# The order of three passes over a tile: the low part of the matrix last

## The chip, the cores and the metric

The kernel runs on one core of a Trainium2 chip. The metric is the device time of one execution in microseconds (us); lower is better. A core has TensorE (matmuls; its weight loads are shown as an engine of their own, PEld), VectorE (DVE), ScalarE (ACT), GpSimd (POOL) and SyncE (SP), which here only issues DMAs. Each engine works through its own list of instructions in order; semaphores tie the lists together.

## The reference

Four graph layers follow each other on 4096 nodes with 128 features. Each layer starts with a layer norm and a relu and adds its result to x. All of them multiply the same dense 4096 x 4096 matrix `adj` (or its transpose) by a 4096 x 128 operand:

```python
support_t = adj @ xt                                # layer 0, "ball"
neigh1 = adj @ x;  neigh2 = adj @ x1                # layer 1, "swish", twice
X_in = A_norm @ X @ W_in;  X_out = A_norm_T @ X @ W_out   # layer 2, rows and columns
z = d * (A @ (d * x)) @ W1 + b1                     # layer 3, "embed"
S = top4(exp(-dist(z, z) / 2));  out = lap(S + A, x) @ W2 + b2
```

All arithmetic is in float32. Each multiplication by the matrix is followed by a mix with a 128 x 128 weight and by pointwise work, norms and sums, different in each layer.

## The kernel before, in words

The matrix has 64 MB and doesn't stay on the core, so it is streamed anew for each multiplication. A sweep is one multiplication for one half of the output's columns: 32 tiles of 128 x 2048 (1 MB each), and for each tile an operand block of 128 x 128 as weights. `SWEEPS` lists 14; the first 12, numbered 0 to 11, are the half-sweeps that this text is about. Sweeps 12 and 13 run differently, behind a search for the four nearest nodes. The result of a sweep grows in four PSUM banks (512 columns each); even and odd sweeps use different halves of PSUM.

Most tiles are multiplied as two parts. The high part is the tile rounded to the type fp32r, the low part is what rounding left over. The operand is split likewise, in groups of four blocks. A tile then takes three passes of four matmuls: operand high by tile low, operand high by tile high, operand low by tile high. Each of the 12 matmuls loads its weights anew. Some tiles, named in `WHOLE` (22 in the 12 sweeps), are multiplied in one pass in full float32 instead, which the profile shows as eight matmuls.

A split tile passes through these hands, in this order:

- SyncE (`load`, issue at L572) loads it into one of four `raw` buffers. It waits until the low part of the tile four loads earlier is made (`lo_ready`), as that work reads `raw` last. Five tiles stay on the core in `kept` buffers.
- ScalarE (`hi_part`, L731 with a sum or L734 without) writes the high part into one of four `hi` buffers, when the tile that used it before is multiplied (`tile_done`).
- VectorE (`lo_part`, L985) writes the low part, `raw` less `hi`, into one of two `lo` buffers, again when its earlier user is multiplied.
- TensorE (`products`, matmuls at L1524) waits for the operand's low part (`sx_lo`), the high part (`hi_ready`) and the low part (`lo_ready`), then runs the three passes, and signals `tile_done` with the last matmul.

The operand's split is done by ScalarE (L877) and VectorE (L1238), once for four tiles. When a sweep is finished, its epilogue (the mix on TensorE, pointwise work on ScalarE and VectorE, sums, norms) is woven into the first 16 tiles of the next sweep: table `WHEN` says behind which tile each step of it stands in each engine's list. These 16 tiles are written out ("peeled"); the other 16 run as two rounds of a loop over eight tiles. The order in each engine's list is fixed when the program is built.

Of the kernel before, what the change touches and what calls it, by code (L numbers as in the profile page):

```python
# [23 lines left out]
BODY = 8  # L24
# [201 lines left out]
def graph_layers(nc, x, adj, adj_t, w_ball_t, b_ball, w_swish, b_swish, w_in, w_out, w_embed, b_embed,  # L226
# [16 lines left out]
    for n, (h, t) in enumerate(LOADED):  # L243
        s = LAST + h
# [7 lines left out]
    hi_no, lo_no, sx_no, hi_tile, lo_tile, sx_end = {}, {}, {}, [], [], []  # L252
# [14 lines left out]
    with ExitStack() as ctx:  # L267
# [3 lines left out]
        def sem(name):  # L271
            return ctx.enter_context(nc.semaphore(name))
# [108 lines left out]
        lo_ready = sem("lo_ready")  # L381
# [26 lines left out]
        def wait(eng, who, e, name):  # L408

            if at[who, e, name] > 0:  # L410
                eng.wait_ge(step[who], at[who, e, name])
# [31 lines left out]
        def wait_operand(eng, s, g):  # L443

            half = g // (NG // 2)
            if s < 2:
                wait(eng, "v", 0, f"out_{g % (NG // 2)}{half}")
                return
            e = OPERAND_OF[s - s % 2] + half + 2
            who, name = OPERAND[KINDS[e]]  # L450
            wait(eng, who, e, name)
# [5 lines left out]
        def wait_tile(eng, s, t, i=0):  # L457

            if (s, t) in last_no:
                eng.wait_ge(raw_in[last_slot[s, t]], 16 * last_no[s, t])  # L460
            elif (s, t) not in ring_no:
                eng.wait_ge(kept_in[SWEEPS[s][1], t], 16)
            else:
                r = ring_no[s, t]
                eng.wait_ge(raw_in[r % RAW], 16 * (r // RAW + 1) + 16 * (BODY // RAW) * i)

        def loaded(s, t):
            if (s, t) in last_no:
                return raw[:, last_slot[s, t], :]
            if (s, t) not in ring_no:  # L470
                return kept_tiles[SWEEPS[s][1], t][:, :]
            return raw[:, ring_no[s, t] % RAW, :]
# [899 lines left out]
        def _(pe):  # L1372
# [84 lines left out]
            def epilogue(e):  # L1457
                kind, half = KINDS[e], e % 2
                if kind == "none":
                    return  # L1460
                when = iter(WHEN[kind, half]["p"])
                yield next(when)
                for q in range(4):
                    mix_quarter(e, q)
                if kind == "embed":
                    yield next(when)
                    wait(pe, "a", e, "z_sq")
                    flat_squares(half)
                    yield next(when)
                    pe.wait_ge(sq_lo, half + 1)  # L1470
                    turn(half, range(HK))
# [24 lines left out]
            for s, (mat, half, src, kind) in enumerate(SWEEPS):  # L1496
                if s >= LAST:
                    break
                if s == 1:
                    wait(pe, "v", 0, "out_31")  # L1500
                if s >= 2:
                    who, name = PSUM_READ[KINDS[s]]
                    wait(pe, who, s, name)

                def products(t, i=0):
                    if t in WHOLE[s]:
                        wait_operand(pe, s, t // GROUP)
                        wait_tile(pe, s, t)
                        if s in SUMMED:
                            pe.wait_ge(hi_ready, hi_no[s, t] + 1)  # L1510
                        parts = ((operand[src][:, t, :], loaded(s, t)),)
                    else:
                        n = sx_no[s, t // GROUP]
                        pe.wait_ge(sx_lo, n + 1 + (BODY // GROUP) * i)
                        pe.wait_ge(hi_ready, hi_no[s, t] + 1 + BODY * i)
                        pe.wait_ge(lo_ready, lo_no[s, t] + 1 + BODY * i)
                        x_hi, x_lo = split_x[:, n % 2, t % GROUP, 0, :], split_x[:, n % 2, t % GROUP, 1, :]
                        tile_hi, tile_lo = hi[:, hi_no[s, t] % HI, :], lo[:, lo_no[s, t] % LO, :]
                        parts = ((x_hi, tile_lo), (x_hi, tile_hi), (x_lo, tile_hi))
                    for j, (w, tile) in enumerate(parts):  # L1520
                        for b in range(4):
                            if s == 0 and t == 0:
                                wait(pe, "v", 0, f"out_{b}0")
                            ins = nc.tensor.matmul(ps[:, 4 * half + b, :], w, tile[:, b * BANK:(b + 1) * BANK],  # L1524
                                                   start=(t == 0 and j == 0), stop=True, skip_group_check=True)
                    ins.then_inc(tile_done, 1)

                epi = Woven(epilogue(s + 1))
                for t in range(PEELED):
                    products(t)  # L1530
                    epi.after(t)
                epi.finish()
                with pe.Fori(0, LOOPS) as i:
                    for t in range(PEELED, PEELED + BODY):
                        products(t, i)
# [67 lines left out]
```

## Time and profile before

| | |
|---|---|
| median of 3 runs | 1679.19 us (1678.15 to 1679.98) |
| profiled execution | 1678.63 us, span 1676.8 us |
| TensorE busy | 1597.5 us, 95% of the span |
| VectorE busy | 1345.1 us, 80% |
| ScalarE busy | 1132.4 us, 68% |
| DMA | 461.05 MB, 275 GB/s in the mean |
| half-sweeps | from 56.18 us to about 1200 us of the span |

The span runs from the first to the last instruction of the profiled execution; the device time is a little longer. Matmuls are pipelined, and a busy TensorE need not be one at its pace: the pace of a stretch is read from the starts of its matmuls. "Idle before" in a row is the time that the engine stood still ahead of an instruction, with what ended it.

### The profile page before, as it was taken

To read this page: it belongs to the slowest core of one execution; us is meant where nothing else is said; L and a number is where in the kernel's file an instruction comes from. 1 tells how busy PE (TensorE), PEld (TensorE's weight loads), DVE (VectorE), ACT (ScalarE), POOL (GpSimd) and SP (SyncE) were. 2 spreads that over 40 slices of the span, in tenths; PEclk is the share of its full clock that TensorE was granted. 3 is DMA by queue.
4 is the path that set the end of the run, shared out by engine and by line. 5 is a ranking of instruction groups with operands and counts; after the bars stand their busy time and mean duration, and the time that the engine had idled before them with its cause. 6 is when DMAs were issued, how large, how long until landed. Compare 5 with 4: busy or idle time off the path is not lost.

```text
span 1676.8 us, 19187 instructions
## 1 busy us (share of the span) xinstructions
PE 1597.5 (95%) x6520; PEld 1175.4 (70%) x6520; DVE 1345.1 (80%) x1151; ACT 1132.4 (68%) x1312; POOL 357.4 (21%) x288
## 2 busy tenths in 40 slices
PE   4699998999999999999999999999998999999998
PEld 3377676778878787877778687777786666654454
DVE  6788888878888888888888888887789999981122
ACT  7878877777867878877767676767666555552222
POOL 4000000000000000000000000000018888887775
PEclk9799999999999999999999999999999999999999
DMA  5499896989889898999889796988500333229997
GB/s 193 171 374 361 296 381 221 357 320 353 326 326 372 290 387 298 380 326 369 333 311 372 289 374 257 367 313 320 203 1 26 107 107 101 69 72 362 345 328 240
DMA packets 76476, 461.05 MB, mean 275 GB/s; under 512 B 9392, under 2 KB 19056, under 8 KB 22128
## 3 DMA queue, kind: packets, MB, share of 16 engines
q1 hardware_dynamic: 72304, 451.67, 72.7%
q0 software_dynamic: 4096, 8.40, 1.6%
q8 instruction: 44, 0.72, 0.2%
q14 instruction: 32, 0.26, 0.0%
HBM read 455.80 MB, written 4.19 MB: 274 GB/s over the span
## 4 chain that ended last, share of the span: by engine, by line
PE 75%; DVE 12%; ACT 6%; POOL 3%; issue 2%; DMA 2%; ACTq 0%; DVEq 0%; SPq 0%
PE ps L1524 53%; PE ps L1452 12%; DVE lo L985 3%; DVE sm L1213 2%; PE ps L1383 2%; DVE sm L1208 2%; PE ps L1421 2%; PE ps L1423 2%; PE ps L1422 2%; ACT hi L734 2%; POOL work L1337 1%; DMA raw<-adj_t 1%; DVE res L1079 1%; ACT operand L652 1%; DVE sq_wide L941 1%
## 5 line engine op out<-in xcount | busy, mean ns | idle before, releaser
L985 DVE TENSOR_TENSOR lo<-raw,hi 128x2048 fp32r<-128x2048 f32 x345 | 789.4, 2291 | 142.9 <-PE ps L1524 109.7
L1524 PE MATMUL ps<-hi,split_x 128*128 128x512 f32 x2896 | 723.3, 392 | 0.0
L1524 PEld LDWEIGHTS ps<-hi,split_x 128*128 128x128 f32 x2896 | 547.2, 189 | 118.1
L734 ACT CAST hi<-raw 128x2048 fp32r<-128x2048 f32 x230 | 438.0, 1913 | 153.4 <-DMA raw<-adj_t 133.4
L1524 PE MATMUL ps<-lo,split_x 128*128 128x512 f32 x1448 | 407.5, 403 | 18.1 <-DVE lo L985 17.7
L1524 PEld LDWEIGHTS ps<-lo,split_x 128*128 128x128 f32 x1448 | 260.2, 189 | 107.9 <-issue 47.6
L731 ACT ACTIVATE hi<-raw 128x2048 fp32r<-128x2048 f32 x123 | 235.7, 1917 | 66.2 <-DMA raw<-adj 36.0
L1328 POOL TENSOR_TENSOR res<-res,bias_last 128x2048 f32<-128x2048 f32 x2 | 9.2, 4603 | 1175.5 <-DVE neg_sq L1256 1175.5
L1452 PE MATMUL ps<-raw,operand 128*128 128x512 f32 x480 | 213.5, 600 | 5.3 <-DMA raw<-adj_t 5.1
L1452 PEld LDWEIGHTS ps<-raw,operand 128*128 128x128 f32 x480 | 91.7, 193 | 112.8 <-issue 110.4
L1366 POOL DMA_INDIRECT operand<-rows,sm x128 | 122.4, 956 | 41.2 <-issue 38.4
L801 ACT ACTIVATE operand<-operand,near_w 128x128 f32<-128x128 f32 x128 | 40.9, 390 | 121.5 <-DMA operand<-rows,sm 121.5
L1421 PE MATMUL ps<-hi 128*128 128x512 f32 x256 | 112.4, 439 | 8.8 <-ACT operand L827 5.7
L1192 DVE TENSOR_TENSOR operand<-operand 128x256 f32<-128x256 f32 x32 | 13.6, 426 | 119.4 <-ACT operand L801 119.3
L1423 PE MATMUL ps<-hi 128*128 128x512 f32 x256 | 101.8, 398 | 0.0
L1422 PE MATMUL ps<-hi 128*128 128x512 f32 x256 | 101.3, 396 | 0.0
L827 ACT ACTIVATE work<-ps,neg_sq 128x1024 f32<-128x1024 f32 x44 | 48.9, 1116 | 37.8 <-PE ps L1423 26.7
L827 ACT ACTIVATE operand<-ps,neg_sq 128x1024 f32<-128x1024 f32 x44 | 48.4, 1115 | 38.4 <-PE ps L1423 20.6
L1524 PE MATMUL ps<-raw,operand 128*128 128x512 f32 x112 | 52.4, 617 | 22.2 <-DVE operand L1067 22.2
L1421 PEld LDWEIGHTS ps<-hi 128*128 128x128 f32 x256 | 48.7, 190 | 34.4 <-ACT operand L827 9.8
L1238 DVE TENSOR_TENSOR split_x<-operand,split_x 128x512 fp32r<-128x512 f32 x95 | 65.1, 685 | 0.3
L827 ACT ACTIVATE raw<-ps,neg_sq 128x1024 f32<-128x1024 f32 x40 | 44.6, 1117 | 29.6 <-PE ps L1423 17.2
(219 smaller groups left out, 1448.6 us busy)
## 6 DMA issues: line engine op xcount, KB each, us to landing
raw<-adj_t SPq DMA_DIRECT2D x355, 1024.0 KB, 5.2
raw<-adj SPq DMA_DIRECT2D x64, 1024.0 KB, 5.1
kept<-adj_t SPq DMA_DIRECT2D x5, 1024.0 KB, 9.4
operand<-rows,sm POOLq DMA_INDIRECT x128, 5.1
rows<-operand SPq DMA_DIRECT2D x7, 256.0 KB, 5.7
out<-res SPq DMA_DIRECT2D x7, 256.0 KB, 7.3
rows<-operand SPq DMA_DIRECT2D x1, 192.0 KB, 2.0
out<-res SPq DMA_DIRECT2D x1, 192.0 KB, 2.1
```

The costliest lines, as they stand in the source:

```text
L731: nc.scalar.activation(hi[:, n % HI, :], tile, ACT.Identity, accum_out=sums[:, half, bass.ds(t + BODY * i, 1)]).then_inc(hi_ready, 1)
L734: nc.scalar.copy(hi[:, n % HI, :], tile).then_inc(hi_ready, 1)
L801: ins = nc.scalar.activation(near_rows[:, r, t, :], near_rows[:, r, t, :], ACT.Copy, scale=near_w[:, k, t:t + 1])
L827: nc.scalar.activation(dist[k % DISTS][:, c * 2 * BANK:(c + 1) * 2 * BANK], pair(n).rearrange("p b n -> p (b n)"), ACT.Identity, bias=neg_ ...
L985: nc.vector.tensor_tensor(lo[:, n % LO, :], loaded(s, t), hi[:, n_hi % HI, :].bitcast(F32), ALU.subtract).then_inc(lo_ready, 1)
L1238: nc.vector.tensor_tensor(split_x[:, n % 2, :, 1, :], operand[src][:, bass.ds(GROUP * g + BODY * i, GROUP), :], split_x[:, n % 2, :, 0, :] ...
L1366: nc.gpsimd.indirect_dma_start(near_rows[:, k % NEAR, t, :], None, rows_dram, bass.IndirectOffsetOnAxis(ap=top_at[:, k, t:t + 1], axis=0)) ...
L1421: nc.tensor.matmul(bank, z_lo, zT[:, 0, cols], start=True, stop=False)
L1422: nc.tensor.matmul(bank, z_hi, zT[:, 1, cols], start=False, stop=False)
L1423: ins = nc.tensor.matmul(bank, z_hi, zT[:, 0, cols], start=False, stop=added_later(k, c))
L1452: ins = nc.tensor.matmul(ps[:, 4 * half + b, :], operand[src][:, t, :], loaded(s, t)[:, b * BANK:(b + 1) * BANK], start=(t == FIRST[half]) ...
L1524: ins = nc.tensor.matmul(ps[:, 4 * half + b, :], w, tile[:, b * BANK:(b + 1) * BANK], start=(t == 0 and j == 0), stop=True, skip_group_che ...
```

## The change

The three passes over a split tile change places: operand high by tile high comes first, operand low by tile high second, operand high by tile low last. The wait for the low part moves from the head of the tile to the place ahead of that last pass. Whole tiles have one pass, and nothing changes for them.

```diff
                         pe.wait_ge(sx_lo, n + 1 + (BODY // GROUP) * i)
                         pe.wait_ge(hi_ready, hi_no[s, t] + 1 + BODY * i)
-                        pe.wait_ge(lo_ready, lo_no[s, t] + 1 + BODY * i)
                         x_hi, x_lo = split_x[:, n % 2, t % GROUP, 0, :], split_x[:, n % 2, t % GROUP, 1, :]
                         tile_hi, tile_lo = hi[:, hi_no[s, t] % HI, :], lo[:, lo_no[s, t] % LO, :]
-                        parts = ((x_hi, tile_lo), (x_hi, tile_hi), (x_lo, tile_hi))
+                        parts = ((x_hi, tile_hi), (x_lo, tile_hi), (x_hi, tile_lo))
                     for j, (w, tile) in enumerate(parts):
+                        if j == 2:
+                            pe.wait_ge(lo_ready, lo_no[s, t] + 1 + BODY * i)
                         for b in range(4):
```

The matmuls of one pass, the signal `tile_done` behind the last matmul, and all other engines' lists stay as they are.

## Rows read from the trace of the kernel before

**Rows 1.** The page, part 4: chain that ended last, shares of the span by line.

```profile
PE ps L1524 53%; PE ps L1452 12%; DVE lo L985 3%; DVE sm L1213 2%; PE ps L1383 2%; DVE sm L1208 2%; PE ps L1421 2%; PE ps L1423 2%; PE ps L1422 2%; ACT hi L734 2%; POOL work L1337 1%; DMA raw<-adj_t 1%; DVE res L1079 1%; ACT operand L652 1%
```

**Rows 2.** List of waits, TensorE's and VectorE's: us in total, times, longest us.

```profile
PE ps L1524 <- DVE lo L985: 17.7, 17, 2.6
...
DVE lo L985 <- PE ps L1524: 113.9, 214, 3.7
```

**Rows 3.** Groups by line: shapes, count | busy us, mean ns | idle before, releasers.

```profile
L985 DVE TENSOR_TENSOR lo<-raw,hi 128x2048 fp32r<-128x2048 f32 x345 | 789.4, 2291 | 142.9 <-PE ps L1524 109.7 <-ACT hi L734 20.1 <-ACT hi L731 12.5
...
L1238 DVE TENSOR_TENSOR split_x<-operand,split_x 128x512 fp32r<-128x512 f32 x95 | 65.1, 685 | 0.3
```

**Rows 4.** Timeline of a steady stretch: start us, us, engine, line, operation [idle before].

```profile
414.85 2.29 DVE L985 TENSOR_TENSOR lo<-raw,hi 128x2048 fp32r<-128x2048 f32 x1 [0.43 <-PE ps L1524]
...
417.20 0.82 PEld L1524 LDWEIGHTS ps<-lo,split_x 128*128 128x128 f32 x4
...
417.38 1.07 PE L1524 MATMUL ps<-lo,split_x 128*128 128x512 f32 x4
...
418.28 1.98 PE L1524 MATMUL ps<-hi,split_x 128*128 128x512 f32 x8
...
420.10 1.10 PE L1524 MATMUL ps<-lo,split_x 128*128 128x512 f32 x4
```

**Rows 5.** The whole chain in order of time: start us, us, what.

```profile
352.65 3.57 PE ps L1383 x32
...
1290.68 3.43 PE ps L1452 x8
```

**Rows 6.** Windows, peeled parts: stretch length, busy PE PEld DVE ACT POOL, clock, DMA, GB/s.

```profile
150.05:205.52 55.47, 51.01 (x193) 35.58 (x193) 44.45 (x66) 51.57 (x66) 0.00 (x0) 0.97 0.80 302
249.61:305.46 55.85, 51.17 (x201) 38.07 (x200) 49.08 (x68) 45.07 (x47) 0.00 (x0) 0.94 0.68 244
...
627.64:680.88 53.24, 50.48 (x222) 39.56 (x221) 45.45 (x45) 46.14 (x61) 0.00 (x0) 0.97 0.85 315
724.86:775.62 50.76, 48.93 (x225) 38.64 (x225) 44.00 (x42) 35.87 (x40) 0.00 (x0) 1.00 0.91 329
...
sum 614.12, PE 596.65 PEld 451.79 DVE 518.54 ACT 470.90 POOL 0.00; mean PE 49.72 PEld 37.65 DVE 43.21 ACT 39.24 POOL 0.00
```

**Rows 7.** Timeline of TensorE at the first tiles.

```profile
56.18 10.03 PE L1524 MATMUL ps<-raw,operand 128*128 128x512 f32 x17 [22.21 <-DVE operand L1067]
```

**Rows 8.** Windows over the 12 loops, columns as in rows 6.

```profile
398.21:442.13 43.92, 43.92 (x193) 35.80 (x193) 38.74 (x20) 32.20 (x20) 0.00 (x0) 1.00 1.00 385
...
sum 527.02, PE 526.37 PEld 425.93 DVE 460.49 ACT 389.82 POOL 0.00; mean PE 43.86 PEld 35.49 DVE 38.37 ACT 32.49 POOL 0.00
```

**Rows 9.** Timelines of VectorE and TensorE in sweep 6.

```profile
654.64 4.49 DVE L985 TENSOR_TENSOR lo<-raw,hi 128x2048 fp32r<-128x2048 f32 x2
...
657.07 1.16 PE L1524 MATMUL ps<-lo,split_x 128*128 128x512 f32 x4 [2.04 <-DVE lo L985]
658.07 3.20 PE L1524 MATMUL ps<-hi,split_x 128*128 128x512 f32 x8
661.06 1.50 PE L1524 MATMUL ps<-lo,split_x 128*128 128x512 f32 x4
```

**Rows 10.** Timeline of TensorE in sweeps 1 and 2.

```profile
189.77 1.17 PE L1524 MATMUL ps<-lo,split_x 128*128 128x512 f32 x4 [2.63 <-DVE lo L985]
...
264.53 1.16 PE L1524 MATMUL ps<-lo,split_x 128*128 128x512 f32 x4 [1.93 <-DVE lo L985]
...
289.93 2.04 PE L1524 MATMUL ps<-lo,split_x 128*128 128x512 f32 x4 [2.56 <-DVE lo L985]
```

**Rows 11.** Timeline of TensorE in sweep 11.

```profile
1151.65 1.16 PE L1524 MATMUL ps<-lo,split_x 128*128 128x512 f32 x4 [1.82 <-DVE lo L985]
```

**Rows 12.** Timeline of ScalarE in a loop.

```profile
404.10 1.92 ACT L734 CAST hi<-raw 128x2048 fp32r<-128x2048 f32 x1 [1.17 <-DMA raw<-adj_t]
...
406.56 1.92 ACT L734 CAST hi<-raw 128x2048 fp32r<-128x2048 f32 x1 [0.55 <-DMA raw<-adj_t]
```

## The prediction

> **What bounds the kernel now.** I read the page first, then the waits, then the groups by line, then the timeline of a stretch without stalls, then windows by part, then the timelines of the worst stalls. The chain of waits puts 53% of the span on the matmul line of the half-sweeps, L1524 [rows 1]: TensorE sets the end there, not the loads and not VectorE. The list of waits shows what it stands still for: the low part of a tile (L985), 17 times, 17.7 us in all, longest 2.6 us; in return VectorE waits 113.9 us, 214 times, for TensorE's tiles [rows 2]. That pair is a ring: `lo` has two buffers, so the low part of tile t+2 cannot begin before tile t is finished. One low part costs 2.29 us and the split of four operand tiles 0.685 us [rows 3], so VectorE needs 2.29 + 0.685/4 = 2.46 us a tile.
>
> The steady stretch shows how tight the ring is [rows 4]. A tile starts at 417.38, its second group of eight matmuls at 418.28, the next tile at 420.10: 2.72 us a tile, 0.227 us a matmul, and eight of them 1.82 us. The low part that this tile needed began at 414.85, 0.43 us after VectorE fell idle, ended at 417.14, and the matmuls began 0.24 us behind it. From the end of one tile to the low part, through 2.29 us of work, back to TensorE, is thus as long as TensorE's own 2.72 us: there is no slack, any delay on VectorE reaches TensorE at once.
>
> **How much is lost.** The half-sweeps are 12 x 32 tiles: 362 in three passes, 22 whole. A whole tile takes 3.43 us; the 32 matmuls that mix a half's result take 3.57 us [rows 5], a set of 16 about half of it, 1.8 us. The 12 peeled parts (first 16 tiles of each sweep, with the epilogue of the sweep before woven in) last 614.12 us together [rows 6]. Without stalls they would need 170 x 2.72 + 22 x 3.43 + 9 x 3.57 + 3 x 1.8 = 575.4 us, so 38.7 us are lost. Of these 2.7 us belong to the first tiles, where 17 matmuls took 10.03 us and not 17 x 0.43 [rows 7] and no low part is used. 36.0 us are left. The loops behind them last 527.02 us [rows 8] for 191 tiles (the last one of sweep 11 lies outside); 191 x 2.72 = 519.5, so 7.5 us are lost in small delays, 0.04 us a tile. 43.5 us is therefore the most that the change can give.
>
> **The change, part by part.** It removes nothing: 12 matmuls and 12 weight loads a tile as before, the same three waits, the same signal at the tile's end. So buffers of `hi` and `lo` come free by the same rule. What moves is the wait for the low part: from the tile's start to behind eight matmuls, 1.82 us later. Queued behind it on TensorE are then only the four matmuls of the low pass; the weight load ahead of them is the one thing that can suffer (below).
>
> *Loops.* The low part now has 1.82 us of slack instead of none, against jitter of some tenths. I take the 7.5 us as gone but for 2 us that I allow for late loads, which a sweep with a head start meets sooner: 5.5 us.
>
> *Sweeps 1, 2, 6 and 7.* Their peeled parts last 55.47, 55.85, 53.24 and 50.76 us [rows 6]. Stall-free: 12 x 2.72 + 4 x 3.43 + 1.8 = 48.2; 14 x 2.72 + 2 x 3.43 + 1.8 = 46.7; 15 x 2.72 + 3.43 + 3.57 = 47.8; 16 x 2.72 + 3.57 = 47.1. Lost: 7.3, 9.1, 5.4, 3.7, together 25.5 us. Here VectorE itself is the bound: sums, scaled additions and statistics of the epilogue stand between two low parts. A reorder on TensorE makes none of that shorter. Following the engines' orders step by step, TensorE stands 1.82 us ahead of where it was as long as it runs on VectorE's heels, once in a stretch and not once a stall, as the next low part is ready when it was before. So 1.8 to 1.9 us in sweep 2, and 2.0 in sweep 7, where four tiles in a row are limited so. In sweep 6 more goes: the low part of tile 8 ends at 656.93 (two in 4.49 us from 654.64), TensorE had been idle 2.04 us and starts at 657.07; behind that its eight matmuls take 3.20 us and not 1.98: they ran at the lower of the clock's two levels, 1.2 GHz [rows 9]; the granted clock of the three parts is 0.97, 0.94 and 0.97 [rows 6]. With eight matmuls moved into the gap some 0.3 us of idling are left, the clock has no reason to fall, and 1.6 us come on top (1.2 here, 0.4 on the next four): 3.6 us with jitter. In sweep 1 the gap of 2.63 us [rows 10] starts after three whole tiles; VectorE's additions and statistics fill it, the new gap comes after the eight matmuls and is as long, so I keep the low clock there and count 2.2. Sum 1.9 + 2.0 + 3.6 + 2.2 = 9.7 us.
>
> *The other eight peeled parts* lose 36.0 - 25.5 = 10.5 us. Of TensorE's 17 waits only five are over 1.81 us: 2.63, 1.93 and 2.56 [rows 10], 2.04 [rows 9], and 1.82 in sweep 11 [rows 11]; only the last lies here, and the cover takes all of it but 0.3. Single stalls under 1.82 us vanish. About 0.1 us a sweep, where TensorE refills behind narrow matmuls, stays, and some for late loads: 8.7 us.
>
> Sum: 5.5 + 9.7 + 8.7 = 23.9; I take 23. The profiled execution took 1678.63 us (span 1676.8), so 1655.6; the median of the three runs is 1679.19, 0.56 above it: 1656 us. From the end of the half-sweeps on nothing changes, all of it starts earlier by the same amount. What is late next is the high part, hence the loads: a high part that had to wait for its load starts at 406.56 after one at 404.10 in a loop [rows 12], so loads can land 2.46 us apart, under TensorE's 2.72. But over a whole loop the window shows a DMA share of 1.00 at 385 GB/s in 43.92 us [rows 8], and 16 x 2.72 = 43.5 us would need a little more.
>
> **The weight load at the new wait.** At a satisfied wait the weights are in time: the loads for the tile at 417.38 began at 417.20, and that tile started exactly 2.72 us before the next [rows 4]. So a wait met long ahead costs nothing measurable; the two ends are 0 and 0.18 us (that lead lost) a tile, 362 times. I take 0, since the row is of the same kind of wait on the same engine. The Trainium skill, "TensorE: Matmul & The Clock Gate", Part 2, says that TensorE pulls weight loads ahead of matmuls in flight. By that rule a wait in mid-tile could stop the pull, which is the slower rival; by the row it does not when the signal has come.
>
> **Rivals.** (a) *Loads bind.* If 43.92 us is the shortest a loop can be, the loops give 12 x 0.25 = 3 us and not 5.5, and head starts of sweeps 1, 2, 6, 7 and of those with single stalls melt by half before the next sweep: 3 + 18.4/2 = 12 us, 1667. For it: share 1.00. Against: 2.46 us between two landings. (b) *More goes than the cover.* Where TensorE finishes earlier VectorE's 113.9 us of waiting shrink too, all falls of the clock vanish (0.03 x 55.5 + 0.06 x 55.9 + 0.03 x 53.2 = 6.6 us) and loads come earlier: 7.5 + 10.0 + 18.5 = 36 us, 1643. Against: the stalls sit in VectorE's own work. (c) *The wait only moves.* TensorE gains at the tile's start and stands at the third pass as long: 1678 +- 3. It decides where VectorE limits throughout; but it needs 2.46 us a tile against 2.72, and stretches of pure VectorE work are short. (d) *Slower:* the added stop in every tile breaks the pull-ahead of weights. A restart after a stall shows the price: the first four matmuls take 1.16 to 1.17 us [rows 9, 10, 11] against 1.07 [rows 4], 0.10 us. 362 x 0.10 = 36 us, less 23: 1692. It turns to slower from 23/362 = 0.064 us a tile on.
>
> **From cases to numbers.** Forecast 0.60 (own range 1648 to 1664), (a) 0.18, (b) 0.11, (c) 0.06, (d) 0.05. The range from 1643 to 1669 takes in (a) and part of (b) and leaves out (c), (d) and the far side of (b). 0.2% is 3.4 us, what a measurement of this kernel can tell from no change. Faster: forecast, (a), (b) and a little less for their edges, 0.88; within 0.2%: 0.07; slower: 0.05.
>
> **What would show it.** TensorE's waits for L985 fall from 17.7 us to 3 to 6 us, and they now stand before matmuls on `lo` that follow `hi`; loops last 43.5 to 43.8 us; sweep 6 has no low clock at tile 8, sweep 1 still has one; peeled parts of 1, 2, 6, 7 are shorter by 2.2, 1.9, 3.6 and 2.0; VectorE's waits for TensorE stay near 100 us. Wrong would be: tiles in a loop above 2.75 us (d), new waits of TensorE on `hi` of more than 5 us (a), a gain in sweep 1 or 2 over 3 us (b).

## The result, and the profile after

The changed kernel takes 1669.69 us (median of six executions, 1667.19 to 1673.06) beside 1679.26 us for the kernel before: a ratio of 0.9945, 95% interval 0.9931 to 0.9958. It is faster by some 9.6 us, where 23 were forecast, and 0.7 us beyond the upper end of the range. The profiled execution took 1671.8 us, its span is 1669.9; it is the one that the rows below come from. Ratios are made from the executions within 1.5% of a kernel's fastest, which leaves out four of the ten of e8 below.

The page, part 4, the chain that ended last by line:

```profile
PE ps L1525 36%; PE ps L1452 12%; DMA raw<-adj_t 8%; DVE lo L985 6%; DMA raw<-adj 4%; ACT hi L734 3%; DVE sm L1213 2%; PE ps L1383 2%; DVE sm L1208 2%; PE ps L1421 2%; PE ps L1423 2%; PE ps L1422 2%; ACT operand L652 1%; POOL work L1337 1%; ACT hi L731 1%
```

The matmul line, now L1525, fell from 53% [rows 1] to 36%, and the loads of the matrix rose from 1% to 12%. The list of waits says the same from the other side (us in total, times, longest):

```profile
ACT hi L734 <- DMA raw<-adj_t: 143.8, 133, 4.5
...
DVE lo L985 <- ACT hi L734: 55.1, 73, 1.9
DVE lo L985 <- PE ps L1525: 51.6, 97, 3.5
ACT hi L731 <- DMA raw<-adj: 46.1, 43, 3.3
DVE lo L985 <- ACT hi L731: 41.2, 42, 3.6
...
PE ps L1525 <- DVE lo L985: 12.4, 26, 2.6
...
PE ps L1525 <- ACT hi L731: 3.8, 6, 0.9
...
PE ps L1525 <- ACT hi L734: 1.0, 3, 0.6
```

VectorE's 113.9 us of waiting for TensorE [rows 2] have become 51.6, and its waiting for the high part, 20.1 + 13.6 us in the same list before, is now 55.1 + 41.2. VectorE stands behind ScalarE, and ScalarE behind the loads. TensorE's own wait for the low part fell only from 17.7 [rows 2] to 12.4 us.

Where did it go, by part of a sweep? The windows of the peeled parts (stretch, length, busy time of PE PEld DVE ACT POOL, granted clock, DMA share, GB/s); sweeps 1, 2, 6 and 7 and the sum:

```profile
148.08:201.07 52.99, 49.40 (x193) 34.42 (x192) 43.48 (x67) 50.41 (x66) 0.00 (x0) 1.00 0.84 316
245.55:299.78 54.23, 49.20 (x201) 35.41 (x199) 48.00 (x69) 44.72 (x47) 0.00 (x0) 1.00 0.71 259
...
620.19:672.25 52.06, 50.04 (x221) 38.18 (x220) 45.27 (x46) 46.27 (x61) 0.00 (x0) 1.00 0.88 330
719.92:768.31 48.39, 47.94 (x226) 39.22 (x225) 43.96 (x43) 35.15 (x40) 0.00 (x0) 1.00 0.95 343
...
sum 597.18, PE 586.10 PEld 451.56 DVE 514.12 ACT 469.41 POOL 0.00; mean PE 48.84 PEld 37.63 DVE 42.84 ACT 39.12 POOL 0.00
```

and the windows of the loops of sweeps 3 to 8, and the sum over all twelve:

```profile
393.12:436.64 43.52, 43.52 (x193) 36.04 (x192) 38.36 (x20) 32.21 (x20) 0.00 (x0) 1.00 1.00 382
483.75:527.27 43.52, 43.52 (x194) 36.04 (x193) 38.72 (x20) 32.70 (x20) 0.00 (x0) 1.00 1.00 388
575.83:620.19 44.36, 44.13 (x193) 35.83 (x192) 37.69 (x21) 30.66 (x21) 0.00 (x0) 1.00 0.96 363
672.25:719.92 47.67, 46.20 (x194) 35.05 (x193) 38.56 (x21) 34.10 (x37) 0.00 (x0) 1.00 0.95 352
768.31:818.75 50.44, 45.89 (x193) 35.42 (x192) 38.78 (x21) 34.95 (x36) 0.00 (x0) 1.00 0.89 340
866.59:910.11 43.52, 43.52 (x194) 36.04 (x193) 38.73 (x20) 32.38 (x20) 0.00 (x0) 1.00 1.00 389
...
sum 539.36, PE 530.33 PEld 427.35 DVE 461.08 ACT 389.46 POOL 0.00; mean PE 44.19 PEld 35.61 DVE 38.42 ACT 32.46 POOL 0.00
```

The peeled parts gave 614.12 [rows 6] - 597.18 = 16.9 us. The loops took 539.36 - 527.02 [rows 8] = 12.3 us back. Net these two give 4.6 of the 6.9 us by which the profiled span is shorter; 0.4 us come ahead of sweep 0, and the stretch behind the half-sweeps is 1.9 us shorter (477.6 and 479.5), though nothing in it was changed. It differs from run to run (476.1 us in the changed kernel's second profile, e0 below). The loops lose their time in an odd way: four (sweeps 0, 3, 4, 8) last 43.52 us, which is 16 x 2.72 to the last digit, while that of sweep 7 lasts 50.44. In that one the DMA engines are less busy (0.89) than in the four fast ones (0.98 to 1.00), and move fewer bytes in a second.

The chain in order of time shows what the slow loop of sweep 7 runs on (start us, us, what):

```profile
761.97 7.89 DMA raw<-adj
...
770.05 2.01 ACT hi L731 x2
...
772.17 2.30 DVE lo L985
...
774.65 7.90 DMA raw<-adj
...
782.74 2.01 ACT hi L731 x2
...
784.87 2.30 DVE lo L985
...
787.35 7.64 DMA raw<-adj
```

TensorE isn't in it. A load takes 7.9 us from issue to landing; 0.2 us later ScalarE makes the high part, then VectorE the low part, and with its end (774.47) the `raw` buffer is free and the load four tiles later is issued, 4.8 us after the landing. That is one round of a ring of four buffers: (7.9 + 4.8) / 4 = 3.17 us a tile, and 50.44 / 16 is 3.15. By the same sum the ring is slower than TensorE's 2.72 us as soon as a load takes over 4 x 2.72 - 4.8 = 6.1 us. In the loops of the kernel before the mean from issue to landing, over the loads that land in a loop, was 5.1 to 5.9 us, in the changed kernel's fast loops of sweeps 0, 3, 4 and 8 it is 5.2 to 6.0, in the others 6.4 to 7.6. The page's part 6 has the medians over all loads (issue, KB, us to landing), which were 5.2 and 5.1 us before:

```profile
raw<-adj_t SPq DMA_DIRECT2D x355, 1024.0 KB, 6.1
raw<-adj SPq DMA_DIRECT2D x64, 1024.0 KB, 7.1
```

### The profile page after: what moved, and what is told of

Read it like the earlier page. It is cut to its first block, busy times and chain, and to the rows that moved or that the text cites. A ratio compares the mean times of both kernels' runs of the same rounds, so it can differ in the third digit from the quotient of the medians.

```text
span 1669.9 us, 19168 instructions
## 1 busy us (share of the span) xinstructions
PE 1590.0 (95%) x6520; PEld 1175.6 (70%) x6520; DVE 1342.1 (80%) x1151; ACT 1131.2 (68%) x1312; POOL 357.6 (21%) x288
## 4 chain that ended last, share of the span: by engine, by line
PE 57%; DVE 15%; DMA 12%; ACT 8%; issue 4%; POOL 3%; SPq 0%; ACTq 0%; DVEq 0%
PE ps L1525 36%; PE ps L1452 12%; DMA raw<-adj_t 8%; DVE lo L985 6%; DMA raw<-adj 4%; ACT hi L734 3%; DVE sm L1213 2%; PE ps L1383 2%; DVE sm L1208 2%; PE ps L1421 2%; PE ps L1423 2%; PE ps L1422 2%; ACT operand L652 1%; POOL work L1337 1%; ACT hi L731 1%
## 5 line engine op out<-in xcount | busy, mean ns | idle before, releaser
L985 DVE TENSOR_TENSOR lo<-raw,hi 128x2048 fp32r<-128x2048 f32 x345 | 787.1, 2290 | 144.0 <-ACT hi L734 53.2
L1525 PE MATMUL ps<-hi,split_x 128*128 128x512 f32 x2896 | 726.8, 393 | 7.0 <-ACT hi L731 3.8
L1525 PEld LDWEIGHTS ps<-hi,split_x 128*128 128x128 f32 x2896 | 541.1, 188 | 134.5 <-issue 10.0
L1525 PE MATMUL ps<-lo,split_x 128*128 128x512 f32 x1448 | 392.9, 393 | 13.2 <-DVE lo L985 12.4
L1525 PEld LDWEIGHTS ps<-lo,split_x 128*128 128x128 f32 x1448 | 267.8, 188 | 84.8 <-DVE lo L985 31.4
L1366 POOL DMA_INDIRECT operand<-rows,sm x128 | 122.4, 956 | 41.2 <-issue 37.2
L1192 DVE TENSOR_TENSOR operand<-operand 128x256 f32<-128x256 f32 x32 | 13.6, 426 | 122.9 <-ACT operand L801 122.8
L1525 PE MATMUL ps<-raw,operand 128*128 128x512 f32 x112 | 52.3, 616 | 22.2 <-DVE operand L1067 22.2
```

The costliest lines, as they stand in the source:

```text
L985: nc.vector.tensor_tensor(lo[:, n % LO, :], loaded(s, t), hi[:, n_hi % HI, :].bitcast(F32), ALU.subtract).then_inc(lo_ready, 1)
L1366: nc.gpsimd.indirect_dma_start(near_rows[:, k % NEAR, t, :], None, rows_dram, bass.IndirectOffsetOnAxis(ap=top_at[:, k, t:t + 1], axis=0)) ...
```

## The experiments

Three theories stood against each other. Theory 1: the order of the passes does on the engines what was forecast, and the loads, late in a ring of four buffers, take the gain back. Theory 2: the new order itself makes tiles slower. Theory 3: the DMA engines have no more to give. In every comparison the kernel before ran on the same chip beside the others. The sums of peeled parts and loops are those of one profiled execution each. The edits are shown in part.

**The changed kernel once more (e0).**

> The changed kernel once more, on the chip of the three variants beside it. Loops of all sweeps together 535 to 542 us (539.4 in the first profile, 527.0 before), peeled parts 596 to 599 us (597.2, 614.1 before); time 1667 to 1673 us. If the slow loops sit in other sweeps than 6, 7 and 9 this time, what starts them differs from run to run, which the theory of the order itself cannot give.

Measured: 1669.04 us, ratio 0.9944 (0.9928 to 0.996). In its profile, of an execution of 1663.27 us, the peeled parts sum to 597.48 us as before, the loops to 531.44 and not to 539.36. The slow loops are those of the same sweeps but for sweep 5, which lasts 43.52 us now, and they are differently slow: sweep 10 has 46.54 us and sweep 7 45.23. The peeled parts are the stable term, the loops the loose one: of the 8.5 us between the two profiled executions 7.9 are theirs. The loops' sum lay below what was expected.

**The new order in the loops alone (e1), in the peeled parts alone (e2).**

```diff
+    if not (t >= PEELED):            # e2: if not (t < PEELED)
+        parts = ((x_hi, tile_lo), (x_hi, tile_hi), (x_lo, tile_hi))
-    if j == 2:
+    if len(parts) == 3 and j == (2 if t >= PEELED else 0):     # e2: t < PEELED
         pe.wait_ge(lo_ready, ...)
```

> The new order in the loops (tiles 16 to 31) alone, the old order in the peeled parts. Theory 1 (loads late: a raw buffer is held some 4.8 us from landing to the next issue, and where TensorE comes close to the loads more of them are under way, their time to landing goes from 5 to 7 or 8 us, and four buffers give (7.6 + 4.8)/4 = 3.1 us a tile): without the head start of the peeled parts the loads keep their distance, loops 43.5 to 44.2 us each, about 524 us together, loads land in under 6 us, time 1674 to 1677 us. Theory 2 (the new order itself, its wait in mid-tile, slows the loops of sweeps 6, 7 and 9): loops 539 us as in the changed kernel, peeled parts 614, time 1688 to 1692 us. Theory 3 (the DMA engines are full): loops not under 527 us, time 1679.

> The new order in the peeled parts alone, the old order in the loops. Theory 1: TensorE comes to the loops with the same head start of 1 to 2.5 us, meets the loads, and the loops lose as in the changed kernel or more, since a late load now holds up the whole tile: 535 to 545 us together, time 1668 to 1676 us. Theory 2: loops as before, 527 us, time 1679 - 17 = 1662 us. Theory 3: loops about 527 to 530, as a head start is given back at once: 1663 to 1668 us.

Measured for e1: 1674.73 us, ratio 0.9978 (0.996 to 0.9996); peeled parts 612.81, loops 523.93, seven of the eleven at 43.52 to 43.59 us. The new order makes no tile slower: theory 2 has lost its ground. For e2: 1682.73 us, ratio 1.0015 (0.9998 to 1.0033); peeled parts 607.16, loops 541.19. The sums over the twelve loops of e1 and of e2:

```profile
sum 523.93, PE 520.70 PEld 428.48 DVE 462.70 ACT 391.04 POOL 0.00; mean PE 43.39 PEld 35.71 DVE 38.56 ACT 32.59 POOL 0.00
...
sum 541.19, PE 533.54 PEld 429.52 DVE 461.93 ACT 389.56 POOL 0.00; mean PE 44.46 PEld 35.79 DVE 38.49 ACT 32.46 POOL 0.00
```

The loops of e2 run the *old* order and are 14 us slower than before. It is what leaves the peeled parts that makes loops slow, not what runs in them. But e2's total was expected lower: its peeled parts gained 7 us only, and why they gained less than the changed kernel's 17 isn't shown. Half of the change alone is worth little: 0.2% less time in e1, no clear change in e2.

**Loads of half the rows (e3 with the new order, e6 with the old).** After the first four loads only 64 of the 128 rows of a tile are loaded; the others keep what lay there, so the products are of other data.

```diff
-    sp.dma_start(raw[:, r % RAW, :], src[bass.ds((t + BODY * i) * P, P), ...])
+    rows_ = P if r < RAW else P // 2
+    sp.dma_start(raw[0:rows_, r % RAW, :], src[bass.ds((t + BODY * i) * P, rows_), ...])
```

> The changed kernel with loads of 64 of 128 rows in the half-sweeps (the other rows keep what an earlier tile left, so the products are of other data; all instructions on the engines stay). Theory 1 and 3: loops 43.5 us in all sweeps, 522 us together, loads land in under 4.5 us, time 1679 - 17 - 5 to 7 = 1655 us, or less where the peeled parts waited for loads too. Theory 2: loops of 6, 7 and 9 stay at 46 to 50 us and the time at 1667 us or more.

> The old order with loads of 64 of the 128 rows after the first four (half of the bytes; the other rows keep what earlier loads left): the control of the same edit on the changed kernel. Theory 1: the old order loses to VectorE, not to loads, so most of the time before stays: 1670 to 1679 us, loops 521 to 527. If it falls to 1655 or less, the gain of the half loads has nothing to do with the order of the passes.

Measured: e3 1652.26 us, ratio 0.9845 (0.9817 to 0.9873); loops 521.34. e6 1675.25 us, ratio 0.997 (0.9959 to 0.9981); loops 525.07. The kernel before ran at 1679.53 us beside e3 and at 1680.0 beside e6, so the half loads with the new order gain 27.3 us and with the old order 4.8: with late loads out of the way the order of the passes is worth 22.5 us. One expectation fell: the latency was to go under 4.5 us and stayed at 5.1 to 5.7. What changed is that it no longer rose in any loop. The windows of e3's loops of sweeps 3 and 7 show something else that hadn't been expected:

```profile
392.63:436.15 43.52, 43.52 (x193) 36.04 (x192) 38.73 (x20) 32.25 (x20) 0.00 (x0) 1.00 0.86 194
...
761.41:804.93 43.52, 43.52 (x193) 36.04 (x192) 39.24 (x21) 34.27 (x36) 0.00 (x0) 1.00 0.89 198
```

Half the bytes kept the DMA engines busy for 86 to 89% of the time, not for half of it. The edit thus says that loads took the gain, not yet by which way.

**Eight raw buffers (e4 with the new order, e5 with the old).** The five tiles that stayed on the core are given up and their space made into four more `raw` buffers; those tiles are loaded like the others. The last stage then loads four tiles more.

```diff
-RAW, HI, LO = 4, 4, 2
-KEPT = ((4, 9, 14), (4, 9))
+RAW, HI, LO = 8, 4, 2
+KEPT = ((), ())
```

> The changed order with eight raw buffers in place of four raw and five kept tiles, so up to seven loads can be under way; the matrix tiles that were kept are loaded in each sweep like the others (some 20 more loads of 1 MB in the half-sweeps, more bytes). Theory 1 (the ring of four raw buffers sets the pace: latency of a load 7 to 7.6 us + 4.8 us from landing to the next issue, divided by four buffers, is over 2.72 us): with eight buffers (7.6 + 4.8)/8 = 1.55 us, and even at a latency of 12 us 2.1 us; the loops take 43.5 us in most sweeps, sum 521 to 526 us, in all 1648 to 1662 us. Theory 3 (the DMA engines themselves can't give more than about 340 to 390 GB/s there): the extra bytes make it worse, loops sum 540 or more, in all 1675 or more. Theory 2 (the new order itself slows the loops) is as the changed kernel: loops 535 to 540, 1670.

> The old order with eight raw buffers, no kept tiles: the control of the run before. Theory 1: TensorE and VectorE, not the loads, set the pace of the old order, so as before or a little less: loops 521 to 527 us, peeled parts 610 to 615, in all 1670 to 1680 us. Theory 3: the extra bytes cost, 1685 or more.

Measured: e4 1661.39 us, ratio 0.9885 (0.9859 to 0.9912); e5 1685.88 us, ratio 1.0026 (1.0014 to 1.0039). Loops of sweeps 2, 6, 7 and 9 and the sum of e4:

```profile
297.67:341.22 43.55, 43.55 (x193) 35.96 (x192) 40.10 (x21) 33.37 (x21) 0.00 (x0) 1.00 0.93 375
...
664.88:708.51 43.63, 43.63 (x193) 35.96 (x192) 40.17 (x21) 34.50 (x38) 0.00 (x0) 1.00 1.00 401
756.76:800.28 43.52, 43.52 (x193) 36.05 (x192) 38.73 (x20) 31.98 (x32) 0.00 (x0) 1.00 1.00 397
...
940.92:984.44 43.52, 43.52 (x193) 36.05 (x192) 38.73 (x20) 31.58 (x20) 0.00 (x0) 1.00 0.99 402
...
sum 520.33, PE 520.19 PEld 430.03 DVE 467.92 ACT 384.24 POOL 0.00; mean PE 43.35 PEld 35.84 DVE 38.99 ACT 32.02 POOL 0.00
```

The same DMA engines deliver 397 to 402 GB/s where they gave 340 and 352 in the changed kernel; theory 3 is out. The loads did not get quicker: they take 7.1 us on average in the loops of sweeps 1, 6 and 9 and 8.3 in that of sweep 2 (over the 12 loads a loop whose landing the trace gives), where the changed kernel's slowest loop had 7.6, and these loops still last 43.52 to 43.63 us. A ring of eight takes (8.3 + 4.8) / 8 = 1.64 us a tile, so a late load costs nothing. That is theory 1 by its own number: the latency stays, the buffers are doubled, the loss goes. Between e5 and e4 lie 24.5 us, again the worth of the order alone. Their sums over the peeled parts, e5 and then e4, and over the loops of e5:

```profile
sum 612.38, PE 594.57 PEld 450.61 DVE 518.19 ACT 484.40 POOL 0.00; mean PE 49.55 PEld 37.55 DVE 43.18 ACT 40.37 POOL 0.00
...
sum 592.44, PE 584.09 PEld 454.13 DVE 508.69 ACT 472.70 POOL 0.00; mean PE 48.67 PEld 37.84 DVE 42.39 ACT 39.39 POOL 0.00
...
sum 525.07, PE 525.07 PEld 425.34 DVE 460.45 ACT 374.09 POOL 0.00; mean PE 43.76 PEld 35.44 DVE 38.37 ACT 31.17 POOL 0.00
```

Both pay about 11 us in the last stage, which takes 490 us of the span and not 479.5 as before, as TensorE stands 18.8 us for its first load behind the search (e4; us in total, times, longest):

```profile
PE ps L1449 <- DMA raw<-adj_t: 18.8, 1, 18.8
```

**What makes the loads late (e7, e8, e9).** Theory 1a: loads issued in bunches share the engines and so take longer. Theory 1b: the long latency has a cause of its own. e7 writes SyncE's loop out, as the waits of the other two need that; it is their control. In e8 each load also waits until the load two before it has landed, in e9 until TensorE has finished the tile five loads before.

```diff
-                for t in range(PEELED):
+                for t in range(NK):                      # e7, e8, e9: no loop behind it
+    if r >= 2:                                           # e8
+        sp.wait_ge(raw_in[(r - 2) % RAW], 16 * ((r - 2) // RAW + 1))
+    if r >= RAW and before >= 1:                         # e9
+        sp.wait_ge(tile_done, before)
     sp.dma_start(raw[:, r % RAW, :], ...)
```

> The changed kernel with SyncE's loop over the loads written out (16 more issues in a row in place of two rounds), nothing else. Control for the next two. All theories: as the changed kernel, 1663 to 1673 us; loops sum 530 to 540 us, several of them over 44.4 us with loads of 6.4 us and more. If all loops go to 43.5 us, SyncE's loop itself was late, and theory 1 is incomplete.

> As the run before, and each load also waits until the load two before it has landed, so that at most two are under way. Theory 1a (the loads take 7 to 8 us because three and four of them are issued in a bunch and share the engines; the ring of four buffers without slack then keeps the bunch): loads fall to about 5.0 us, one can land every 2.5 us, the slow loops go to 43.5 to 44.3 us, sum 521 to 528, in all 1656 to 1664 us. Theory 1b (the long latency has its own cause and only the ring turns it into lost time): the loads stay at 6.5 to 7.9 us in some loops, two under way then give one load in 3.3 to 3.9 us, those loops become 52 us and longer, in all 1680 us or more.

> As the control, and each load also waits until TensorE has finished the tile five loads before it, so that loads are issued at TensorE's pace of 2.72 us and not at VectorE's of 2.3 to 2.5. Theory 1a: the bunches are gone, loads of 5 to 5.8 us, loops 521 to 528 us in sum, in all 1656 to 1664 us (the peeled parts may lose 1 to 2 us as loads start later there). Theory 1b: no change of the latencies, loops 530 to 545, in all 1665 to 1675 us.

Measured: e7 1665.08 us (0.991, 0.9886 to 0.9933), loops 535.20; e9 1664.25 us (0.9907, 0.9883 to 0.9931), loops 531.26, with 6.5 to 6.9 us a load in its six slow loops. In time, pacing by TensorE changes nothing; but in the slow loops it hardly paces: the first loads of sweeps 1, 2, 9 and 10 are still issued 2.20 us apart there, while in the fast loops of sweeps 0, 3, 4 and 8 they stand at 2.72. e8 spreads from 1672.9 to 1706.58 us, median 1693.17 (ratio 1.0033, 0.9998 to 1.0068; the profiled execution took 1701.95). ScalarE's timeline in the loop of sweep 6 of e8, with never more than two loads under way (start us, us, engine, line, operation, idle before it):

```profile
688.14 1.92 ACT L730 ACTIVATE hi<-raw 128x2048 fp32r<-128x2048 f32 x1 [2.52 <-DMA raw<-adj]
690.58 1.92 ACT L730 ACTIVATE hi<-raw 128x2048 fp32r<-128x2048 f32 x1 [0.44 <-DMA raw<-adj]
694.54 1.92 ACT L730 ACTIVATE hi<-raw 128x2048 fp32r<-128x2048 f32 x1 [1.95 <-DMA raw<-adj]
```

Loads land 2.44 us apart and then 3.96, and take 6.7 us on average there; two in 6.7 us is 3.35 us a tile, and that loop lasts 53.99 us, 3.37 a tile, while the loops of sweeps 0, 3, 4 and 8 stay at 43.52 with 5.1 to 5.3 us a load. Few loads under way don't make a load quick: 1a has fallen in e8. e9 doesn't test it where it matters.

The trace's packet records give one more step. A load is cut into 16 shares, and each ends with a record of 4 bytes. The ends of the shares of two loads in the changed kernel:

```
loop of sweep 4, load issued 489.14, landed 494.27: 16 ends from 493.09 to 493.91
loop of sweep 7, load issued 774.65, landed 782.55: 15 ends from 778.58 to 779.27, then one at 782.18
```

The landing follows the last end by 0.36 and 0.37 us. Where the load is quick, its 16 shares end within 0.8 us of each other; in the slow loop all but one end within 0.7 us and the last comes 2.9 us behind them, and only with it has the tile landed. The eight packets of that share follow each other without a gap from 779.25 us on, while the first of the load's others began at 775.61: it started late, it did not move slowly. The Trainium skill, "DMA: Bandwidth & Descriptors", section "Why a DMA increments its semaphore by 16 and not by 1", says that only the full 16 means that all data has landed; these records agree. In the slow loop of sweep 6 several shares of a load come late, by 1 to 1.5 us. Which engines are late and why, the records don't tell, as they don't name one. That stays open.

**Eight buffers and the first loads ahead of time (e10).** Three of the four buffers that stand idle in e4's last stage take the first three loads behind the search.

```diff
-        slot = n % 2 if n < EARLY else (EARLY % 2, 1 - EARLY % 2, 2, 3)[(n - EARLY) % 4]
+        slot = (n % 2 if n < EARLY else (6, 7, 5)[n - EARLY] if n < EARLY + 3
+                else (EARLY % 2, 1 - EARLY % 2, 2, 3)[(n - EARLY - 3) % 4])
-            for at_ in loads[EARLY:EARLY + 2]:
+            for at_ in loads[EARLY:EARLY + 5]:
```

> The changed order with eight raw buffers as before, and in the last stage three of the four buffers that stood idle there take the first loads behind the search, ahead of time, where the kernel with kept tiles had its tiles at hand. The half-sweeps as with eight buffers (end about 1168 us of the span). The last stage then lacks the wait of 18.8 us for its first load; it is back to 479 to 484 us: in all 1649 to 1655 us. If the other waits only take its place, 1661 as before.

Measured: 1650.39 us (1650.24 to 1650.86), ratio 0.9826 (0.9803 to 0.9849): the fastest of all. The last stage is back at 480 us of the span. Its loop of sweep 6 lasts 43.63 us with loads of 8.7 us on average. Its chain by line has no load among its rows, and its waits read (columns as above):

```profile
PE ps L1525 56%; PE ps L1452 12%; DVE sm L1213 2%; PE ps L1421 2%; PE ps L1383 2%; PE ps L1423 2%; PE ps L1422 2%; DVE lo L985 2%; DVE sm L1208 2%; DVE res L1079 1%; DVE sq_wide L941 1%; POOL work L1337 1%; ACT hi L734 1%; ACT operand L761 1%; ACT operand L652 1%
```

```profile
DVE lo L985 <- PE ps L1525: 89.3, 193, 3.2
...
PE ps L1525 <- DVE lo L985: 6.9, 6, 2.5
```

## Why the prediction missed, step by step

*The step that failed* is the term of the loops: "I take the 7.5 us as gone but for 2 us that I allow for late loads", 5.5 us of gain. It was -12.3 us in the profiled execution (-4.4 in e0's). The forecast named the next thing that is late, "the high part, hence the loads", and then priced it by how close two landings can follow each other, 2.46 us [rows 12]. That is a throughput. What decided was a round trip: issue, landing, high part, low part, next issue, divided by the four buffers. Most of its terms stood in the rows of before: 1.92 us of ScalarE [rows 12] and 2.29 of VectorE [rows 3]. With some 0.6 us of handing over between the engines, as the slow loop shows it, they make 4.8 and leave 10.88 - 4.8 = 6.1 us to a load, and the loads of before took up to 5.9 us on average in a loop. 0.2 us of slack hung on a latency that the change raised.

*The peeled parts* were forecast with 9.7 + 8.7 = 18.4 us and gave 16.94: 7.65 in the four heavy ones and 9.29 in the other eight. Of the four heavy sweeps 1, 2, 6 and 7, forecast with 2.2, 1.9, 3.6 and 2.0, the windows give 2.5, 1.6, 1.2 and 2.4. Sweep 6 is the one that was mis-sized, in two places. TensorE at its tile 8 in the changed kernel (columns as in rows 9):

```profile
648.58 2.10 PE L1525 MATMUL ps<-hi,split_x 128*128 128x512 f32 x8 [1.59 <-DVE split_x L1238]
650.78 1.20 PE L1525 MATMUL ps<-lo,split_x 128*128 128x512 f32 x4
```

The eight matmuls did move: they run while the low part is made, and at the high clock (2.10 us, where they had taken 3.20 [rows 9]). But ahead of them TensorE now stands for the operand's low part (`sx_lo`), which the tile still waits for at its head and which VectorE makes behind its statistics: 1.59 us here and 0.81 in e4, where the forecast left 0.3 us of idling. And the 1.6 us for the clock can't be put down to the order. e5 and e6, in the old order, stand idle at the same place for 2.02 and 2.05 us, as the kernel before did for 2.04, and there the next eight matmuls take 2.00 us and the window's clock is 1.00. In e1, again in the old order, it falls (2.03 us idle, then 3.54 for the eight). Why it falls in two of these runs and not in the other two isn't shown. Between e5 and e4, both at clock 1.00, the order alone gives 51.64 - 49.60 = 2.0 us in sweep 6.

*With the loads out of the way* the sum holds. Between e5 and e4, where buffers and loads are the same, the peeled parts lose 612.38 - 592.44 = 19.9 us against the 18.4 forecast, and the loops 525.07 - 520.33 = 4.7 against 5.5: together 24.7 against 23.9, and 43.5 that were there to lose. The four heavy parts give 2.6, 2.0, 2.0 and 2.6 us. Part of the fit is luck: sweep 6 gives 1.6 us less than its term, and the eight lighter parts give 2.0 more than theirs. As differences of whole times the order is worth 24.5 us with eight buffers and 22.5 with half loads. e10 is 28.4 us below the kernel before in the same parts; 3.7 of them are the buffers', as e5 has them in the old order.

*What was to show the steps.* TensorE's waits for L985 were to be 3 to 6 us and VectorE's for TensorE near 100: 12.4 and 51.6 us in the changed kernel, 6.9 and 89.3 in e10. Loops of 43.5 to 43.8 us: in four of its eleven whole loops they are (43.52), in seven not (44.36 to 50.44). Sweep 1 was to keep its low clock and didn't; the clock is 1.00 there. It stands for an idle stretch of 2.57 us now, where 2.63 [rows 10] had let the clock fall before; why it doesn't fall now isn't shown. The order isn't what decides it: e1, with the old order in this part, stays at 1.00 around 2.61 us, and e3, with the new order, falls to 0.94 around 2.57. The gain in sweep 1 stayed under the 3 us that spoke for (b).

*The rivals.* (a), "loads bind", 1667 us, came nearest in time (chance 0.18), and was right that loads would take back a part of the gain. Its mechanism was wrong: 43.92 us is not the shortest loop, 43.52 is, at up to 389 GB/s in the changed kernel and 402 in e4, and the slowest loops have *less* share (0.89 to 0.95). New waits of TensorE on `hi` of over 5 us were to show it; they are 3.8 + 1.0. The waits of the engines in front of it show it instead. (b), 36 us: no run has it. (c): the wait did not just move, as e4 shows. (d): at 2.72 us a tile (43.52 / 16) the wait in mid-tile costs nothing. The pull-ahead of weight loads that the Trainium skill, "TensorE: Matmul & The Clock Gate", Part 2, describes goes on across a wait that has been met: that loop has PEld at 36.04 us beside PE at 43.52.

*Why loads are later after the change* is shown in part. e2 shows that it comes out of the peeled parts. VectorE's timeline where sweep 2's loop begins on TensorE, at 299.78 us, suggests how (changed kernel, columns as above):

```profile
299.76 8.90 DVE L985 TENSOR_TENSOR lo<-raw,hi 128x2048 fp32r<-128x2048 f32 x4 [0.99 <-ACT hi L734]
```

Four low parts without a gap, 2.2 us each, where before each waited for TensorE's 2.72 us. A tile's low part may now come later, so VectorE works off a backlog at its own pace, and frees buffers for loads 2.2 us apart, quicker than the 2.42 to 2.48 us at which loads land in a burst. After that the ring of four has no slack to come apart again. The loops of sweeps 0, 3, 4 and 8, whose first loads are issued 2.57 to 2.82 us apart in the changed kernel, stayed at 43.52 or 43.53 us in every run of the whole changed order. That it is this which makes one share of a load late is argued, and e9, whose pacing did not reach those first loads, doesn't settle it.

## What to carry to other kernels

Price a ring of buffers by its round trip, not by the rate at which its parts can follow each other: the time from issue to landing, plus what the buffer's readers take, over the number of buffers, against the pace of the engine that it feeds. Where that leaves a few tenths of a microsecond, a change that speeds up the engines behind can lose more there than it gains, and the loss looks like idle DMA engines. Then test it by the number of buffers: that leaves the latency as it is and takes away its price.

## What the hardware showed that was not expected

- A load of 1 MB took 5.2 us from issue to landing on average in one loop (sweep 4) and 7.6 us in another (sweep 7) of the same execution, with fewer bytes moving in the second (388 and 340 GB/s). With at most two under way it still took 6.7 us (e8).
- The 16 shares of a load ended within 0.8 us in a quick loop; in the slowest loop one came 2.9 us behind the others, as it had begun late.
- Loads to 64 partitions moved 194 GB/s at a DMA share of 0.86: a packet of 8 KB took 0.57 us on average there (loop of sweep 3) and 0.33 in e4's loop of sweep 7.
- The clock fell in sweep 1 around an idle stretch of 2.63 us before [rows 10], and stayed at 1.00 around one of 2.57 us after and of 2.61 us in e1. At one place of sweep 6 it fell behind 2.03 and 2.04 us of idling (e1, before) and stayed up behind 2.02 and 2.05 us (e5, e6), with the same order of matmuls.
